# A graph layer with experts: histogram digits cut 98 by 64, destinations scaled by ScalarE, x added by a token's first expert

## The edit

Six things. The low digit of the histogram goes from 128 values to 64 and the high one from 49 to 98; TensorE holds the high digits as the stationary side, 128 wide, and moves the 64 low ones; two copies and two products by a constant bring the counts back to 128 by 49. The gathers of the found rows wait for one histogram group each. ScalarE computes 49 times (destination - first of the window), and VectorE only adds. `x` is stored a second time, into the even rows of `ytab`, and only the odd ones are zeroed. Each token's list entry has a fourth word, 1.0 for the first expert and 0 for the second, and VectorE adds this word times the tile's x to the result. The last stage no longer loads x from `xtab` and adds two arrays instead of three.

```diff
+    LO, HI = P // 2, 2 * NB
-        HB1, HB2 = HC * P // 2, HC * NB // 2
+        HB1, HB2 = HC * LO // 2, HC * HI // 2 + P - HI
+        hist_lo = [... v=LO ...]
+        hist_wide = [part(AW + 2 * HB1 + s * HB2, HB2).bitcast(BF16) for s in range(2)]
+        hist_hi = [a[:, 0:HC * HI].rearrange("p (c v t) -> p c v t", v=HI, t=2) for a in hist_wide]
+        def hist_rows(s, c):
+            at = c // 2 * 2 * HI
+            return hist_wide[s][:, at:at + 2 * P].rearrange("p (v t) -> p v t", t=2)[:, :, c % 2]
-        kept = sb("kept", [P, RING, 3], I32)
+        kept = sb("kept", [P, RING, 4], I32)
-        hist_ps = bank[0][:, 0:NB]
+        hist_ps, deg_ps = bank[0][:, 0:LO], bank[0][:, P:P + NB]
 sync, store_x
                 sp.dma_start(xtab[...], pair_x[s][:, 0:nb, :]).then_inc(x_out[s], 16)
+                sp.dma_start(pairs[ds(j * (2 * P), (nb - 1) * P + rows), 0:D].rearrange("(b p) d -> p b d", p=rows), pair_x[s][0:rows, 0:nb, :]).then_inc(x_out[s], 16)
 sync, zeros of ytab
-            rows = ytab[0:n * P, :].rearrange("(r p) d -> p r d", p=P)
+            second = pairs[0:n * P, D:2 * D].rearrange("(r p) d -> p r d", p=P)
 sync, expert stage
-                sp.dma_start(F[:, ds((i - 1) * BLK7, BLK7), :], xtab[...]).then_inc(x_in, 16)
 gpsimd
             for t in range(NWT):
+                if t > 0:
+                    pool.wait_ge(hist_ready, t)
                 pool.indirect_dma_start(found[:, t, :], ...)
 scalar, count_window
                 for m in range(3):
                     count_below(spare[:, m * P:(m + 1) * P], tile, below[:, m, ds(t, 1)], signs[:, 2 + m, ds(t, 1)])
+                nc.scalar.activation(rel_w[:, t, :], tile, ACT.Identity, bias=first_n[:, t:t + 1], scale=float(NB))
 tensor
-                    last = pe.matmul(hist_ps, hist_lo[s][:, c // 2, :, c % 2], hist_hi[s][:, c // 2, :, c % 2], ...)
+                    last = pe.matmul(hist_ps, hist_rows(s, c), hist_lo[s][:, c // 2, :, c % 2], ...)
             (after the last group)
+            pe.wait_ge(hist_copied, 1)
+            for m in range(2):
+                last = pe.matmul(deg_ps, hist_c[:, m, :], halves[:, m, :], start=(m == 0), stop=(m == 1))
+            last.then_inc(deg_mapped, 1)
 vector
-            dve.tensor_tensor(rel_w, dst_w, first_w[:, :].unsqueeze(2).to_broadcast([P, NWT, P]), ALU.subtract)
-            dve.scalar_tensor_tensor(rel_w, rel_w, float(NB), hi_w, ALU.mult, ALU.add)
+            dve.tensor_tensor(rel_w, rel_w, hi_w, ALU.add)
             dve.wait_ge(hist_done, 1)
-            dve.tensor_scalar(degs[:, 0, :], hist_ps, 1.0, None, ALU.max).then_inc(deg_clipped, 1)
+            dve.tensor_copy(hist_c[:, 0, 0:LO], hist_ps[0:HI, :])
+            dve.tensor_copy(hist_c[:, 1, LO:P], hist_ps[0:HI, :]).then_inc(hist_copied, 1)
+            dve.wait_ge(deg_mapped, 1)
+            dve.tensor_scalar(degs[:, 0, :], deg_ps, 1.0, None, ALU.max).then_inc(deg_clipped, 1)
+            dve.memset(entry[:, :, :, 0, 3].bitcast(F32), 1.0)
 vector, result
-                dve.tensor_scalar(yo[:, s, :], yo[:, s, :], kept[:, s, 2:3].bitcast(F32), None, ALU.mult).then_inc(y_ready, 1)
+                dve.tensor_scalar(yo[:, s, :], yo[:, s, :], kept[:, s, 2:3].bitcast(F32), None, ALU.mult)
+                dve.drain()
+                dve.scalar_tensor_tensor(yo[:, s, :], xg[:, s, :], kept[:, s, 3:4].bitcast(F32), yo[:, s, :], ALU.mult, ALU.add).then_inc(y_ready, 1)
 vector, add_pairs
-                dve.tensor_tensor(F[0:q, b], F[0:q, b], pair[:, :, 0], ALU.add)
-                dve.drain()
-                dve.tensor_tensor(F[0:q, b], F[0:q, b], pair[:, :, 1], ALU.add).then_inc(y_summed, 1)
+                dve.tensor_tensor(F[0:q, b], pair[:, :, 0], pair[:, :, 1], ALU.add).then_inc(y_summed, 1)
```

More of the change, by code:

```diff
@@ L113, in gnn_kernel @@
         EW = NHG * HC
-        OHW = max(OHB * WB * (P + WV), 2 * HC * (P + NB) + EW) // 2
+        OHW = max(OHB * WB * (P + WV), 2 * (HC * (LO + HI) + 2 * (P - HI)) + EW) // 2
         with nc.sbuf_tensor("counts_r", [P, AW], F32R) as counts_r:
@@ L125, in gnn_kernel @@
         oh_v = [part(AW + OHB * OH1 + s * OH2, OH2).bitcast(BF16).rearrange("p (c v t) -> p c v t", v=WV, t=2) for s in range(OHB)]
-        HB1, HB2 = HC * P // 2, HC * NB // 2
-        hist_lo = [part(AW + s * HB1, HB1).bitcast(BF16).rearrange("p (c v t) -> p c v t", v=P, t=2) for s in range(2)]
-        hist_hi = [part(AW + 2 * HB1 + s * HB2, HB2).bitcast(BF16).rearrange("p (c v t) -> p c v t", v=NB, t=2) for s in range(2)]
+        HB1, HB2 = HC * LO // 2, HC * HI // 2 + P - HI
+        hist_lo = [part(AW + s * HB1, HB1).bitcast(BF16).rearrange("p (c v t) -> p c v t", v=LO, t=2) for s in range(2)]
+        hist_wide = [part(AW + 2 * HB1 + s * HB2, HB2).bitcast(BF16) for s in range(2)]
[3 more added lines that the diff above has]
+            return hist_wide[s][:, at:at + 2 * P].rearrange("p (v t) -> p v t", t=2)[:, :, c % 2]
         src_i = part(0, EW).bitcast(I32)
@@ L220, in gnn_kernel @@
         below = sb("below", [P, 3, NWT])
+        first_n = sb("first_n", [P, NWT])
         signs = sb("signs", [P, 5, NWT])
@@ L232, in gnn_kernel @@
         b1T = sb("b1T", [P, HK, NEXP])
+        hist_c = sb("hist_c", [HI, 2, P])
+        halves = sb("halves", [HI, 2, NB])
         degs = sb("degs", [P, 2, NB])
@@ L312, in gnn_kernel @@
         iotas, consts, b1_in = sem("iotas"), sem("consts"), sem("b1_in")
-        hist_ready, hist_used, hist_done = sem("hist_ready"), sem("hist_used"), sem("hist_done")
+        hist_ready, hist_used, hist_done, hist_copied, deg_mapped = sem("hist_ready"), sem("hist_used"), sem("hist_done"), sem("hist_copied"), sem("deg_mapped")
         deg_clipped, deg_root, rs_ready = sem("deg_clipped"), sem("deg_root"), sem("rs_ready")
@@ L341, in gnn_kernel @@
         x_out = [sem("x_out0"), sem("x_out1")]
-        x_in = sem("x_in")
         tables, tables_col, tiles_ready, b1_turned, b1_ready = (
@@ L363, in x_out_total @@
         def x_out_total(parity):
-            return 16 * sum(j % 2 == parity for j in range(NPAIR + 1))
+            return 32 * sum(j % 2 == parity for j in range(NPAIR + 1))
         def res_out_total(m):
@@ L465, in _ @@
                     sp.wait_ge(slow_res_out, stored)
+            pairs = ytab[0:2 * N, :].rearrange("(n k) d -> n (k d)", k=2)
             def load_res(j, s, nb):
@@ L472, in store_x @@
                 sp.wait_ge(x_made, j * 2 + (nb + 2))
+                rows = P if nb == 2 else TAIL
                 sp.dma_start(xtab[ds(j * (2 * P), nb * P), :].rearrange("(b p) d -> p b d", p=P), pair_x[s][:, 0:nb, :]).then_inc(x_out[s], 16)
+                sp.dma_start(pairs[ds(j * (2 * P), (nb - 1) * P + rows), 0:D].rearrange("(b p) d -> p b d", p=rows), pair_x[s][0:rows, 0:nb, :]).then_inc(x_out[s], 16)
             sp.wait_ge(prod_copied, NB + 2)
@@ L478, in _ @@
             sp.wait_ge(consts, 1)
-            ROUNDS, n = NPAIR // 2 - 1, N * 2 // P
+            ROUNDS, n = NPAIR // 2 - 1, N // P
             step = n // ROUNDS
-            rows = ytab[0:n * P, :].rearrange("(r p) d -> p r d", p=P)
+            second = pairs[0:n * P, D:2 * D].rearrange("(r p) d -> p r d", p=P)
             with sp.Fori(0, ROUNDS) as i:
@@ L485, in _ @@
                     load_res(i * 2 + (s + 2), s, 2)
-                sp.dma_start(rows[:, ds(i * step, step), :], zeros[:, :].unsqueeze(1).to_broadcast([P, step, D])).then_inc(y_zeroed, 16)
-            sp.dma_start(rows[:, ROUNDS * step:n, :], zeros[:, :].unsqueeze(1).to_broadcast([P, n - ROUNDS * step, D])).then_inc(y_zeroed, 16)
-            sp.dma_start(ytab[n * P:2 * N, :], zeros[0:2 * N - n * P, :]).then_inc(y_zeroed, 16)
+                sp.dma_start(second[:, ds(i * step, step), :], zeros[:, :].unsqueeze(1).to_broadcast([P, step, D])).then_inc(y_zeroed, 16)
+            sp.dma_start(second[:, ROUNDS * step:n, :], zeros[:, :].unsqueeze(1).to_broadcast([P, n - ROUNDS * step, D])).then_inc(y_zeroed, 16)
+            sp.dma_start(pairs[n * P:N, D:2 * D], zeros[0:N - n * P, :]).then_inc(y_zeroed, 16)
             store_x(NPAIR - 2, 0, 2)
@@ L528, in _ @@
                     sp.sem_inc(w_landed, 1)
-                sp.dma_start(F[:, ds((i - 1) * BLK7, BLK7), :], xtab[ds((i - 1) * (BLK7 * P), BLK7 * P), :].rearrange("(b p) d -> p b d", p=P)).then_inc(x_in, 16)
             for s in range(RING - 2, RING):
@@ L539, in _ @@
                 sp.wait_ge(y_out[s], sent)
-            pairs = ytab[0:2 * N, :].rearrange("(n k) d -> n (k d)", k=2)
             half = BPG // 2
@@ L925, in count @@
                 for c in range(HC):
-                    last = pe.matmul(hist_ps, hist_lo[s][:, c // 2, :, c % 2], hist_hi[s][:, c // 2, :, c % 2], start=False, stop=False, skip_group_check=True)
+                    last = pe.matmul(hist_ps, hist_rows(s, c), hist_lo[s][:, c // 2, :, c % 2], start=False, stop=False, skip_group_check=True)
                 last.then_inc(hist_used, 1)
@@ L974, in place_degrees @@
```

(25 more changed lines are left out.)

## What the kernel has to compute

```python
deg_out, deg_in = clip(count(src), 1), clip(count(dst), 1)
h = x * rsqrt(deg_out)[:, None]
m = segment_sum(h[src], dst) * rsqrt(deg_in)[:, None]
v = m @ W_gc + b_gc + (x @ W_res + b_res)
vals, idx = top_k(v @ Wg + bg, 2)            # 64 experts, capacity 1024
gates = softmax(vals)
core = sum over both experts of gate * (gelu(v @ w1[e] + b1[e]) @ w2[e] + b2[e])
y = v + core
y = (y - mean(y, 0)) * rsqrt(var(y, 0) + 1e-5) * gamma + beta
out = layernorm(x + y)
```

## Where the time went without the edit

| | us |
|---|---|
| median of 3 runs | 1628.77 (1626.96 to 1630.55) |
| profiled execution, own time | 1627.4 |
| its span | 1625.6 |
| PE, DVE, ACT busy in the span | 1458.5, 1117.0, 689.6 |
| ACT busy in each 10 us from 120 to 170 us | 8.78, 9.55, 8.86, 8.97, 9.40 |
| DVE busy in each 10 us from 130 to 160 us | 10.00, 10.00, 10.00 |
| last gather of sources landed, by the chain of waits | 172.6 |
| DMA from 1525 to 1545 us | 387 or 388 GB/s |
| first read of `ytab` on the chain of waits | 1514.47 to 1527.64 |

### Profiler output for the unedited kernel

How to read it: one execution, slowest core, us unless ns; L and a number is a source line. 1 busy time by engine, 2 the same in 40 slices (tenths; PEclk the granted TensorE clock), 3 DMA queues, 4 the chain that set the end, 5 groups by cost and what they waited for, 6 DMA issues and landing times.

```text
span 1625.6 us, 41887 instructions
## 1 busy us (share of the span) xinstructions
PE 1458.5 (90%) x11580; PEld 1236.4 (76%) x11581; DVE 1117.0 (69%) x2598; ACT 689.6 (42%) x1579; POOL 480.9 (30%) x442
## 2 busy tenths in 40 slices
PE   4989849999999999999999995999999999999343
PEld 4777637888888888888888883898988888888342
DVE  7989897887887887887887883344444444444586
ACT  1649474444444344344444441333333333333247
POOL 5457100121121111111112113455555555554000
PEclk9999969999999999999999997899999999999675
DMA  9222110101101101101101203975768757761764
GB/s 302 74 70 86 33 37 14 40 15 52 39 13 52 39 13 52 39 13 52 39 13 52 70 10 98 325 254 187 239 208 277 233 179 258 255 202 55 277 203 158
DMA packets 146062, 188.11 MB, mean 116 GB/s; under 512 B 16084, under 2 KB 114167, under 8 KB 145730
## 3 DMA queue, kind: packets, MB, share of 16 engines
q1 hardware_dynamic: 126002, 150.59, 28.5%
q0 software_dynamic: 18144, 35.99, 7.0%
q10 hardware_dynamic: 1872, 1.02, 0.2%
HBM read 141.42 MB, written 51.21 MB: 119 GB/s over the span
## 4 chain that ended last, share of the span: by engine, by line
PE 79%; DVE 8%; POOL 3%; issue 3%; ACT 3%; DMA 2%; DVEq 2%; SPq 0%; POOLq 0%; ACTq 0%
PE banks L1037 35%; PE banks L1143 15%; PE banks L1152 13%; PE banks L1025 9%; DVE work L1242 3%; POOL work L588 2%; PE banks L1129 2%; PE banks L1056 1%; POOL work L583 1%; PE banks L926 1%; ACT big L885 1%; PE banks L945 1%; DMA work<-ytab 1%; DVE big L1645 1%; DVE big L1643 1%
## 5 line engine op out<-in xcount | busy, mean ns | idle before, releaser
L1037 PE MATMUL banks<-parts_r,counts_r 128*128 128x512 f32 x2401 | 602.7, 400 | 1.0 <-issue 1.0
L1037 PEld LDWEIGHTS banks<-parts_r,counts_r 128*128 128x128 f32 x2401 | 437.8, 189 | 87.2 <-issue 1.2
L775 ACT CAST counts_r<-banks 128x784 fp32r<-128x784 f32 x392 | 300.2, 817 | 428.3 <-PE banks L1025 428.3
L1242 DVE TENSOR_TENSOR work<-edge,iota_two 128x1024 bf16<-128x1024 bf16 (+1 forms) x784 | 434.0, 622 | 29.4 <-PE banks L1025 22.0
L610 POOL DMA_INDIRECT lists<-entry,slot x98 | 119.5, 1219 | 715.9 <-DVEq L1494 642.4
L1143 PE MATMUL banks<-work 128*128 128x128 f32 x1984 | 250.3, 280 | 6.6 <-ACT work L834 5.1
L1143 PEld LDWEIGHTS banks<-work 128*128 128x128 f32 x1984 | 233.2, 193 | 19.6 <-issue 9.7
L1152 PE MATMUL banks<-big,work 128*128 x992 | 234.6, 379 | 0.0
L1605 DVE COPY work<-work 128x1024 f32 x125 | 93.3, 747 | 183.9 <-PE banks L1143 131.5
L1025 PEld LDWEIGHTS banks<-work 128*128 128x128 bf16 x3136 | 152.8, 99 | 73.2 <-issue 72.1
L1025 PE MATMUL banks<-work 128*128 128x98 bf16 x3136 | 185.0, 210 | 18.6 <-DVE work L1242 9.0
(11 more groups left out here) (208 smaller groups left out, 1131.0 us busy)
## 6 DMA issues: line engine op xcount, KB each, us to landing
work<-in_L_gnn_w_dram SPq DMA_DIRECT2D x64, 512.0 KB, 4.0
big<-in_L_gnn_w_dram SPq DMA_DIRECT2D x64, 512.0 KB, 4.9
ytab<-zeros SPq DMA_DIRECT2D x11, 1024.0 KB
big<-in_L_gnn_b_dram SPq DMA_DIRECT2D x64, 128.0 KB, 4.9
restab<-big SPq DMA_DIRECT2D x7, 896.0 KB, 4.1
big<-xtab SPq DMA_DIRECT2D x7, 896.0 KB
res_mem<-restab SPq DMA_DIRECT2D x24, 256.0 KB, 2.8
xtab<-pair_mem SPq DMA_DIRECT2D x24, 256.0 KB, 2.2
```

The source lines that it names most:

```text
L775: nc.scalar.copy(counts[h][:, :, i * WB * WN:(i + 1) * WB * WN].rearrange("p b (h w) -> p h b w", h=2), built_ps[i % 2][:, :, 0:WB * WV // ...
L1037: last = pe.matmul(agg_ps[h], counts[h][:, b, :], parts[:, b, :], start=(b == 0), stop=(b == NB - 1))
L1242: return dve.tensor_tensor(hot, digits.rearrange("p (c t) -> p c t", t=2).unsqueeze(2).to_broadcast([P, c, n, 2]), iota_two[:, 0:n, :].uns ...
```

## Measured

The kernel now needs 0.83% more time.

| | before | changed |
|---|---|---|
| median of 8 runs, us | 1629.07 (1626.91 to 1630.55) | 1642.32 (1640.86 to 1644.22) |
| ratio, 95% interval | | 1.0083 (1.0072 to 1.0094) |
| profiled execution, own time, us | 1627.4 | 1644.65 |
| its span, us | 1625.6 | 1642.8 |

The change costs 13.3 us by the medians, 0.8%, and the interval leaves out 1.

A forecast was written before the change was run, and what follows sets the result against it. It took VectorE, then ScalarE while counting windows, to bound the first stage, and transfers the end; expert tiles would keep pace. Savings 3 + 8.5 = 11.5 us, less half a microsecond, gave 1617.8 us; range 1609 to 1624.

The forecast's parts named there:

- the overlap in the expert stage: Expert stage: VectorE waits 183.9 us for 125 tiles ahead of the weight copy, so a third operation leaves the tiles' pace unchanged.
- about 0.4 us: Expert stage: the forecast length of the third operation that VectorE gets per tile.
- The strongest way to the other side: A quarter of the third operation reaches TensorE's tiles, 12 us; ScalarE takes first-stage gains plus 2 us: 1634 us; slower 0.04.
- The first stage: Source-number digits and window counting: shorter digits and no subtraction, less ScalarE's added work and the histogram's mapping, save 3 us.
- 5 us from the first 40 groups: First stage: VectorE's shorter digits in the first 40 groups gain 5 us, which remains as an earlier start.
- 3.5 for the subtraction: First stage: the subtraction taken from VectorE lies on the path, so its 3.5 us go.
- 2 for the mapping back: End of the histogram: two copies, the mapping by TensorE and the clip add about 2 us.
- ScalarE became the limit as forecast: Window counting: ScalarE, already 88 to 96% busy, gets 25 more activations, 9.8 us, eating most of VectorE's gain there.
- The end: Last groups of eight blocks: one VectorE addition goes, 14.3 us; transfers then set the pace, leaving about 8.5 us saved.
- The reload of x: Expert stage: dropping it gives back about as much as the last tile's later result costs, 0.5 us.

## Looking back

### Why the prediction was wrong

The forecast was 1617.8 us, 11 us faster; measured were 1642.32 against 1629.07 us, 13.3 us slower. The cause is the third operation that each of 124 expert tiles got on VectorE, the one that adds x. It stands between the end of TensorE's second layer and VectorE's next weight copy, which a later first layer needs. With it left out, and all else of the change kept, the kernel took 1608.93 us, 17.8 us less than the kernel before; so it costs 31 us.

**The step that failed** is the overlap in the expert stage. The prediction read the 183.9 us that VectorE stands idle ahead of 125 weight copies, 131.5 of them put down to TensorE, as room for a third operation, and concluded that "the tiles keep their pace". The 183.9 us are no slack. They are 1.37 to 1.40 us in 92 of 125 tiles before and in 107 of 125 after, and in the changed kernel they still sum to 180.5 us. VectorE's sequencer spends them on the loop's branches and registers and on loading the word that describes the tile (the load alone is 0.30 us in the trace). TensorE was named though its instruction had ended 0.76 us before the copy, and the one that the copy needs a tile earlier still. The real slack was the wait for the second layer ahead of a result, 70.9 us or 0.57 us a tile, and it wasn't there in every tile: in the kernel before TensorE's first layer already started as soon as it could behind the copy (0.33 to 0.40 us) in 64 of 124 tiles, in the changed one in 119 of 124. From one result's start to the end of the next copy it took 3.29 us and takes 3.85 us, 0.56 us more: 0.43 us for the operation and 0.11 us through the copy, to rounding. Of that, 0.30 us a tile came out of the wait, which fell to 0.27 us, and 32.0 / 124 = 0.26 us a tile came out as time. The operation was also sized a little low: "about 0.4 us" forecast, 485 ns measured.

That it is the place and not only the amount of work was shown by rearranging: with x and the bias gathered up ahead of the second layer's end, so that one operation of three was left behind it, the kernel took 1617.34 us at the same 1.3 us of VectorE's work a tile. This also lets the result go earlier; that this isn't the main part was shown by a third operation put behind the release, which took 1633.28 us, 24 of the 31 us. Doing the operation twice took 1687.72 us, 0.37 us a tile more for 0.56 us of work, as the wait that was left, 0.27 us a tile, took up 0.22 us of it.

**The strongest way to the other side** was named with the right mechanism, "if a quarter of the third operation reaches TensorE's tiles", 12 us, and given 0.04. It was nearly half, counted on the operation and its gap of 0.56 us: 0.26 us a tile. Its other half, that the first stage gains nothing, did not come. Its terms add up to 1635 us and not 1634 (1628.8 + 12.4 + 2 - 8.5 + 0.5).

**The copy** was not in the sum. It became longer, 747 to 858 ns, and its length goes with how much of GpSimd's launch of the store is left when it starts: with none left it took 0.69 us in both kernels, with about 0.2 us left, the usual case before, 0.75 us (69 tiles), with about 0.4 us left, the usual case after, 0.88 us (75 tiles). In both kernels the launch starts 0.9 us behind the end of the operation that releases the result; the copy starts 1.67 us behind it before and 1.55 us after. With a third operation put behind the release the launch was over before the copy, the copy took 694 ns, and the kernel 1633.28 us; but in the rearranged kernel it took 859 ns at 1617.34 us, so the copy is the smaller part of the loss. The reverse is seen too: where a copy began 0.1 us ahead of a gather's launch, it took 0.69 us and the launch 1.45 us for 1.05. The Trainium skill, page "SBUF — State Buffer", section "SBUF: two separate sides", says that VectorE, in a two-port mode or with two inputs in SBUF, and GpSimd take turns at a shared pair of ports, which the one that starts first holds for its whole instruction. The order of the two agrees with these traces; which mode the copy runs in, none of them shows. That the other "fully blocks" isn't seen: 0.37 us of the store's launch were left when the copy started at 1206.78 in the changed kernel, and the copy was longer by 0.20 us.

**The first stage** was to save 3 us; it saved 7.0 us in the trace, and with this part of the change alone the kernel took 1617.91 against 1626.77 us, 8.9 us less, where 1621 to 1623 us had been expected from the trace. The prediction's own terms, 5 us from the first 40 groups, 3.5 for the subtraction, less 2 for the mapping back, give 6.5 us, and it took 3 without a reason. That 6.5 is near 7.0 is in part luck, as the 5 us did not come: the gathers that wait for the windows' first rows began at 90.40 for 91.75 us, 1.35 us earlier. There VectorE had been the limit, and TensorE became it: of the chain of waits from 36 to 88 us VectorE's digits are 66% before, and after the change it is TensorE all through. In the stretch that counts the windows ScalarE became the limit as forecast (95% of the chain from 126 to 172 us), so of the 12.0 us that the digits cost less of VectorE only 1.7 us were won up to its end. The subtraction gave 3.4 us as forecast. The rest came behind it: six groups of digits and shorter waits for TensorE (2.0 us for 3.1) bring VectorE's result on the degrees 7.0 us early, 191.97 for 198.97 us, where the long operations on the windows had ended 5.1 us early. That TensorE's clock has to do with the shorter waits fits the trace, but no run tried it: before, TensorE had been idle for 6.64 us and came back at a granted clock of 0.50, its lower level; after, it had gone on at 1.00, the upper one.

```profile
185.00:190.00 5.00, 2.35 (x20) 2.08 (x21) 4.52 (x7) 0.00 (x0) 0.00 (x0) 0.50 0.00 0
```

```profile
185.00:190.00 5.00, 5.00 (x67) 4.62 (x64) 3.48 (x5) 1.94 (x4) 0.00 (x0) 1.00 0.00 0
```

(Stretches of the kernel before, then of the changed one; columns: us, busy PE, PEld, DVE, ACT, POOL, then PE's clock, DMA share, GB/s.) The nine groups of digits left gave another 1.1 us. The mapping of the histogram back to 128 by 49 cost 1.1 us and not 2: from the first copy, 207.31 us, to the clip, 208.40.

**The end** was right in its mechanism: 8.5 us forecast, 7.1 us in the trace, and 1617.91 - 1608.93 = 9.0 us between the kernel with the first stage's part alone and the one with all but the third operation (7.8 us of it in the end by their traces). VectorE was left with one addition a group, and then waited for the transfers of each group, 0.74 to 1.5 us. The 8.5 us do not follow from their own figures, which give 2 x 2.29 + 2.47 - 5.4 = 1.6 us a group, some 10 us in six; that they came nearer is luck. The groups followed each other by 6.94 us before, and by 5.42, 5.42, 6.12 and 6.18 us after, so the last ones took longer than the 5.4 us put in.

**The reload of x** was to give back about as much as the late last result costs. Without the third operation and without the reload the stage took 491.5 us; with the reload it took 492.4 us before, and 492.2 us with the first stage's part alone: under 1 us.

### What to carry to other kernels

An idle time is slack only if it changes with what it is said to wait for. Read it at several tiles and in the timeline: if most tiles show the same time to 0.03 us and the releaser ended long before, it is likely the engine's own sequencer, and the next operation put into that loop has to find its room elsewhere. Look then at the distance from the one engine's signal to the other's use of it: where it is at its floor in half the tiles, as here, half the tiles have no reserve, whatever the mean wait says. In a loop over two engines move everything that doesn't need the late input ahead of the wait for it: here this was worth 25 us at the same amount of work. And the moment of a release also sets when another engine's work starts, which can fall on one's own.

### What the runs showed of the hardware

- VectorE's gap in a loop with two branches, a load of a register from SBUF and a few register operations was 1.37 to 1.40 us in most tiles, more than any operation of the tile; one load took 0.30 us. Register instructions do not count as busy: in the changed kernel VectorE showed 239.2 us busy of the 430 us from 1060 to 1490 us, and yet held TensorE up.

```profile
L1657 DVEq TENSOR_LOAD <-edge x14: 301/304/317, 1201.6 to 1256.0; - x14
```

- The same copy of 128x1024 f32 on VectorE had means of 694, 711, 747 and 858 ns in four of the kernels. With none of a store's launch left on GpSimd when it started it took 0.69 us, with 0.2 us left 0.75 us, with 0.4 us left 0.88 us.
- TensorE's first layer started 0.33 to 0.40 us behind the end of VectorE's copy in nearly all tiles of the changed kernel, where it waits for it.
- In the first stage TensorE came back from an idle time of 6.64 us at 187.65 us; the granted clock was 0.50 from 185 to 190 us and 0.84 in the next 5 us, and eight products took 3.58 us, which take 1.89 to 1.97 us at 1.00. In the changed kernel, where the longest idle time there was 2.05 us, it was 1.00 in both stretches.
